# Graph kernel: edges stored densely by source chunk, a send stage of 17 whole-chunk tiles, blocks for the convolutions copied by SyncE, and counting with paired digits

## The chip, the cores and the metric

One Trainium2 chip, one core. The metric is device time in microseconds of the whole program. The core has TensorE (PE), VectorE (DVE), ScalarE (ACT), GpSimd (POOL) and SyncE (SP), 16 DMA engines, and queues for DMA transfers; here SP, ACT and POOL issue them.

## The reference

A graph of N = 3125 nodes with 32 features and E = 50000 directed edges `src -> dst`, with three pseudo-coordinates per edge. Two residual layers: a graph attention layer with a GRU, then a spline convolution whose edge coordinates are first moved by a small network that is itself made of two spline convolutions.

```python
h = relu(layernorm(x))
# layer 0: 4 heads, softmax of leaky_relu(el[src] + er[dst]) over the edges of each dst,
#          weighted sum of feat[src] per dst, GRU cell, elu
x = x + gat_gru(h, src, dst)
h = relu(layernorm(x))
# layer 1: row = src, col = dst; every edge reads 8 of 125 kernel matrices (degree-1 B-spline)
h1 = elu(spline_conv(ones, src, dst, basis, idx, stn1_w, stn1_b))   # mean over the edges of each src
h2 = elu(spline_conv(h1,   src, dst, basis, idx, stn2_w, stn2_b))
t  = elu(h2 @ stn3_w + stn3_b) @ stn4_w + stn4_b
new_pseudo = clip(pseudo + t[dst] - t[src], 0, 1)
x = x + spline_conv(h, src, dst, basis2, idx2, conv_w, conv_b)
```

## The kernel before

The nodes are cut into 25 chunks of 126 nodes (`NC`, `CN`), a chunk into 21 blocks of 6 nodes (`BPC`, `NB`). The edges are kept in two orders: by source block (tensor `slots` in DRAM, records of 8 floats, `SREC`) and by destination block (tensor `drows`). In both, a **section** is 128 edges of each of the 21 blocks of one chunk, so 2688 rows (`SROWS`), partly empty; a block has about 95 edges and each chunk takes one section here, 25 in all. The record in `slots` holds the place of the source node in its block (0 to 5), the node index of the destination, the edge's row in `drows`, the three coordinates and two numbers on the destination.

The program is a row of stages with a barrier between them; in each, every engine runs its own instruction stream, and semaphores order them by hand.

- **Sort** (`build_sort`). SP loads `src`, `dst` and the coordinates, 392 edges on each of 127 partitions. Counting: for each of 14 groups of 28 columns, first of the source, then of the destination, DVE writes one-hots of the block number's two digits (`oh_lo`, 75 values, `oh_hi`, 7 values, layout digit by edge: the 28 edges are innermost) and PE multiplies them per column, `oh_lo[h][:, :, t]` as weights, into a histogram. ACT copies it out. In the second half DVE also does seven scans (`running_counts`) and 56 counts within a column (`same_before`) between groups. Then a chain of small DVE and PE steps makes the first section of each chunk, `sect` and `sect_count`; ACT fills the last, rarely used sections of the two tensors with empty rows. Then 14 ranked pairs of groups: DVE and PE work out the row of each edge, and POOL writes the records with 392 indirect DMAs of 128 rows into `slots`. POOL begins when ACT's fill has landed.
- **Send** (`build_send`), a loop over 25 sections. SP loads the section's `slot` tile (`load_slots`). DVE makes the one-hot of the 6 nodes of each block, and the spline basis `bas` of each edge (three groups of 7 blocks). PE transposes the one-hot, spreads the chunk's node table over the edges (three matmuls of 259 columns), and multiplies `bas` by the one-hot for each block (21 matmuls of 6 columns, `t1`). POOL sends each edge's table row to `drows` with 21 indirect DMAs of 128 rows. DVE may write a send buffer (`load`, `posd`) again when its DMAs of the section before have landed. At the end SP writes `h1rows`.
- **Mid** (`build_mid`): attention over `drows` and the second convolution over `slots`; **nodes**: GRU and node work; **last**: the third convolution over `slots`. Mid and last load a section of `slots` with SP, and POOL gathers 525 tiles of rows in each.

SP's stream of the send stage is short: after the first loads, each turn of its loop waits for `slot_used` and issues one load.

Of the kernel before, what the change touches and what calls it, by code (L numbers as in the profile page):

```python
# [8 lines left out]
I32 = mybir.dt.int32  # L9
# [23 lines left out]
GB, NGR = 7, 3  # L33

# [5 lines left out]
GT = 28  # L40
NG = ET // GT
# [186 lines left out]
def build_sort(nc, a, k_nodes, src, dst, attr, sect, sect_count, slots_dram, drows_dram, rows_dram, ident):  # L228


    with ExitStack() as ctx:
# [14 lines left out]
        lo16 = [sb(f"lo16{k}", [EP, ET], BF16) for k in range(2)]  # L246
        hi = [sb(f"hi{k}", [EP, ET], BF16) for k in range(2)]
# [3 lines left out]
        iota_f = sb("iota_f", [P, LO], F32)  # L251
        iota_t = sb("iota_t", [EP, LO, GT], BF16)
# [5 lines left out]
        empty_s = sb("empty_s", [P, BPC, SREC], F32)  # L258
        empty_d = sb("empty_d", [P, BPC, DREC], F32)
        oh_lo = [sb(f"oh_lo{h}", [EP, LO, GT], BF16) for h in range(2)]  # L260
        oh_hi = [sb(f"oh_hi{h}", [EP, HI, GT], BF16) for h in range(2)]
# [3 lines left out]
        cmax = sb("cmax", [LO, 2], F32)  # L265
        crow = sb("crow", [1, 2, LO], F32)
        sq = sb("sq", [1, 2, NC], F32)
        scum = sb("scum", [1, 2, NC], F32)
        sbase = sb("sbase", [1, 2, NC], F32)
        sbase3 = sb("sbase3", [1, 2, LO], F32)  # L270
        zero_row = sb("zero_row", [1, NC], F32)
        basecol = sb("basecol", [LO, 2], F32)
        cumcol = sb("cumcol", [NC, 2], F32)
        past = [sb(f"past{k}", [NC, MAXSEC], F32) for k in range(2)]
        scount = sb("scount", [1, 4], F32)
# [27 lines left out]
        rowT_out = [sem(f"rowT_out{a}") for a in range(4)]  # L303
# [3 lines left out]
        zeros_set = sem("zeros_set")  # L307
        cmax_set = sem("cmax_set")
# [13 lines left out]
        sec_step = sem("sec_step")  # L322
# [4 lines left out]
        def bcast_rows(a, g, parts):  # L327

            return rows_dram[a:a + 1, bass.ds(g * (GT * EP), GT * EP)].to_broadcast([parts, GT * EP])

        @block.sync
        def _(sp):
# [6 lines left out]
            for k, keys in enumerate((src, dst)):  # L339
                sp.dma_start(key_i[k][0:FULL, :], keys[0:FULL * ET].rearrange("(p t) -> p t", p=FULL))\  # L340
                  .then_inc(edges_in[k], 16)
                sp.dma_start(key_i[k][FULL:EP, 0:REST], keys[FULL * ET:E].rearrange("(p t) -> p t", p=1))\
                  .then_inc(edges_in[k], 16)
            sp.dma_start(attr_sb[0:FULL, :, :], attr[0:FULL * ET, :].rearrange("(p t) d -> p t d", p=FULL))\
              .then_inc(edges_in[2], 16)
            sp.dma_start(attr_sb[FULL:EP, 0:REST, :], attr[FULL * ET:E, :].rearrange("(p t) d -> p t d", p=1))\
              .then_inc(edges_in[2], 16)
            for a in range(4):
                sp.wait_ge(rowT_set, a + 1)
                sp.dma_start(rows_dram[a, :].rearrange("(q r x) -> r q x", q=4, x=EP),  # L350
                             rowT[:, a, :].rearrange("r (q x) -> r q x", q=4)).then_inc(rowT_out[a], 16)
            for a in range(4):
                sp.wait_ge(rowT_out[a], 16)
            for h in range(2):
                load_rows(h, h)
            sp.wait_ge(empties_set, 5)
            sp.dma_start(slots_dram[0:FIXED * SROWS, :].rearrange("(s p b) w -> p s (b w)", p=P, b=BPC),
                         empty_s[:, :, :].rearrange("p b w -> p (b w)").unsqueeze(1)
                         .to_broadcast([P, FIXED, BPC * SREC])).then_inc(tables_empty, 16)
# [3 lines left out]
            prep_sync(sp)  # L363
            with sp.Fori(1, NG // 2) as i:
                for h in range(2):
                    sp.wait_ge(rows_used, i * 2 + (h - 1))
                    load_rows(i * 2 + h, h)

        @block.scalar
        def _(act):  # L370

# [15 lines left out]
            with act.Fori(FIXED, upto) as s:  # L387
                act.dma_start(slots_dram[bass.ds(s * SROWS, SROWS), :].rearrange("(p b) w -> p (b w)", b=BPC),
                              empty_s[:, :, :].rearrange("p b w -> p (b w)")).then_inc(more_empty, 16)
                act.dma_start(drows_dram[bass.ds(s * SROWS, SROWS), :].rearrange("(p b) w -> p (b w)", b=BPC),  # L390
                              empty_d[:, :, :].rearrange("p b w -> p (b w)")).then_inc(more_empty, 16)
                act.wait_ge(more_empty, (s - (FIXED - 1)) * 32)
# [4 lines left out]
        def _(pool):  # L397
# [12 lines left out]
            nc.gpsimd.iota(iota_f[:, :], pattern=[[1, LO]], base=0, channel_multiplier=0,  # L410
# [5 lines left out]
            nc.gpsimd.memset(ones[:, :], 1.0).then_inc(consts_set, 1)  # L416
            nc.gpsimd.memset(empty_s[:, :, :], 0.0).then_inc(empties_set, 1)
# [6 lines left out]
            nc.gpsimd.memset(empty_s[:, :, 2:3].bitcast(I32), 1 << 28).then_inc(empties_set, 1)  # L424
            nc.gpsimd.memset(zero_row[:, :], 0.0).then_inc(zeros_set, 1)
# [7 lines left out]
            with pool.Fori(0, NG // 2) as i:  # L433
                for h in range(2):
                    pool.wait_ge(rec_set, i * 2 + (h + 1))
                    pool.nop(nofuse=True)
                    for t in range(GT):
                        nc.gpsimd.indirect_dma_start(  # L438
                            slots_dram[:, :], bass.IndirectOffsetOnAxis(ap=srow[h][:, t:t + 1], axis=0),
                            rec[h][:, t, :], None, bounds_check=MAXSEC * SROWS - 1, oob_is_err=False)\  # L440
# [5 lines left out]
        def _(pe):  # L446
# [20 lines left out]
            for k in range(2):  # L467
                last = nc.tensor.transpose(bank[0][0:1, k * P:k * P + LO], cmax[:, k:k + 1], ident[0:LO, 0:LO])
            last.then_inc(cmax_turned, 1)
            pe.wait_ge(sec_set, 1)  # L470
            for k in range(2):
                nc.tensor.matmul(bank[1][0:LO, k:k + 1], sbase3[0:1, k, :], ones[0:1, 0:1], start=True, stop=True)
                last = nc.tensor.matmul(bank[1][0:NC, 4 + k:5 + k], scum[0:1, k, :], ones[0:1, 0:1],
                                        start=True, stop=True)
            last.then_inc(sec_turned, 1)
            pe.wait_ge(past_set, 1)
            for k in range(2):
                last = nc.tensor.matmul(bank[2 + k][0:1, 0:MAXSEC], ones[0:NC, 0:1], past[k][:, :],
                                        start=True, stop=True)
            last.then_inc(past_summed, 1)  # L480
# [15 lines left out]
        def _(dve):  # L496
# [3 lines left out]
            def floor_div(out, x, d, link=link):  # L500
# [4 lines left out]
            link(nc.vector.tensor_copy(iota_t[:, :, :],  # L505
                                       iota_f[0:EP, 0:LO].unsqueeze(2).to_broadcast([EP, LO, GT])))
            for k in range(2):
# [5 lines left out]
                link(nc.vector.tensor_scalar(hi[k][:, :], bc[k][:, :], MAGIC, -MAGIC, ALU.add, ALU.add))  # L513
# [3 lines left out]
                link(nc.vector.tensor_copy(lo16[k][:, :], lo[k][:, :]))  # L517
# [13 lines left out]
            def places_in_chunk(k):  # L531
# [1581 lines left out]
```

## Time and profile before

| | |
|---|---|
| median of 3 runs | 3169.8 us (3168.26 to 3172.79) |
| the profiled execution: own time, span | 3175.91 us, 3174.1 us |
| mean granted TensorE clock | 0.817 |
| busy: PE, DVE, ACT, POOL | 61%, 55%, 17%, 63% |
| sort, 0 to 709.7 us | counting to 138, POOL's scatters from 172 |
| send, 709.7 to 1417 us | 525 scatters of POOL |
| mid 1417 to 2323, nodes to 2456, last to the end | |

The shares are means over stages with different limits, so each stage is read by itself. The clock is the share of full speed at which TensorE ran. Times of stages are read from the first and last instructions in the trace.

### The profile page before, as it was taken

Reading aid. Unit: us, or ns where it says so; the run is one execution under the profiler, and the core shown is the slowest. Engines: PE = TensorE matmul, PEld = TensorE weight load, DVE = VectorE, ACT = ScalarE, POOL = GpSimd, SP = SyncE. Lnnn points to the kernel's source line nnn. Section 1 sums busy time; section 2 is a strip of 40 time slices with the busy share of each in tenths; the row PEclk is TensorE's granted clock in tenths of the full one; section 3 lists DMA queues with packets and bytes.
Section 4 is the critical chain, followed back from the end, with each engine's and each line's share of the span. In section 5 each row is a group of like instructions: output and inputs, shape, how many; then the busy total and the mean of one; then the engine's idle time right before and its main releaser. Section 6 shows DMA issues by size and latency. Waiting matters only on the chain. (4 is left out here: it accounts for less than half of the span.)

```text
span 3174.1 us, 44495 instructions
## 1 busy us (share of the span) xinstructions
PE 1921.7 (61%) x12429; PEld 1479.7 (47%) x12429; DVE 1753.1 (55%) x5731; ACT 534.6 (17%) x1466; POOL 1995.4 (63%) x2002
## 2 busy tenths in 40 slices
PE   7810000135444444427999999999985566666666
PEld 7710000034444443324665667777764455554555
DVE  4797666713333333336667666656547565666564
ACT  0000000010000000002232232233211222222221
POOL 0067777767777777768666656556300777777774
PEclk9999999995555555558999999999965787788887
DMA  4332222001000000011211212111200111111111
GB/s 157 110 120 84 88 88 85 4 6 40 15 14 15 15 14 14 14 33 45 55 43 44 53 32 53 43 42 43 46 8 6 18 17 18 17 17 17 18 18 14
DMA packets 111352, 125.74 MB, mean 40 GB/s; under 512 B 56587, under 2 KB 86586, under 8 KB 111163
## 3 DMA queue, kind: packets, MB, share of 16 engines
q1 hardware_dynamic: 48056, 88.31, 8.9%
q0 software_dynamic: 62944, 36.28, 7.2%
q10 hardware_dynamic: 288, 0.49, 0.1%
q14 instruction: 47, 0.39, 0.0%
q8 instruction: 17, 0.28, 0.0%
HBM read 99.76 MB, written 27.73 MB: 40 GB/s over the span
## 5 line engine op out<-in xcount | busy, mean ns | idle before, releaser
L1236 POOL DMA_INDIRECT mid_rows<-h1rows,next_index x525 | 531.7, 1013 | 320.3 <-issue 165.0
L1890 POOL DMA_INDIRECT last_rows<-node,next_index x525 | 520.0, 990 | 293.4 <-issue 287.6
L893 POOL DMA_INDIRECT drows<-load,posd x525 | 527.8, 1005 | 168.4 <-issue 159.5
L438 POOL DMA_INDIRECT slots<-rec,srow x392 | 399.3, 1019 | 298.0 <-issue 298.0
L1311 PE MATMUL mid_bank<-mid_sums,w 125*64 125x126 f32 x3200 | 456.7, 470 | 7.4 <-ACT mid_sums L1274 7.4
L1952 PE MATMUL last_bank<-last_mixed,last_bas 128*125 128x192 f32 x1050 | 291.1, 452 | 251.2 <-DVEq L2032 251.2
L953 PE MATMUL send_bank<-oh,bas 128*126 128x6 f32 x1050 | 224.6, 353 | 314.8 <-DVE bas L1029 314.8
L1952 PEld LDWEIGHTS last_bank<-last_mixed,last_bas 128*125 128x125 f32 x1050 | 260.5, 273 | 281.7 <-issue 254.3
L1300 PE MATMUL mid_bank<-mid_mixed,mid_bas 128*125 128x384 f32 x1050 | 355.4, 495 | 53.0 <-DVEq L1405 53.0
L1311 PEld LDWEIGHTS mid_bank<-mid_sums,w 125*64 125x64 f32 x3200 | 320.9, 164 | 136.8 <-ACT mid_sums L1274 15.4
L953 PEld LDWEIGHTS send_bank<-oh,bas 128*126 128x126 f32 x1050 | 223.0, 332 | 332.4 <-issue 331.3
L1274 ACT COPY mid_sums<-mid_bank 125x384 f32<-125x384 f32 x525 | 251.6, 479 | 340.4 <-PE mid_bank L1300 338.9
L486 PE MATMUL sort_bank<-pg_hi,hist 75*128 75x7 bf16 x784 | 43.7, 168 | 404.8 <-DVEq L639 404.8
L1300 PEld LDWEIGHTS mid_bank<-mid_mixed,mid_bas 128*125 128x125 f32 x1050 | 196.7, 191 | 191.5 <-DVEq L1405 49.4
L1107 DVE TENSOR_TENSOR mid_mixed<-mid_oh,mid_rows 128x384 f32<-128x384 f32 x525 | 252.8, 551 | 28.0 <-DMA mid_rows<-h1rows,next_index 28.0
L1920 ACT COPY last_sums<-last_bank 125x192 f32<-125x192 f32 x525 | 167.5, 319 | 498.7 <-PE last_bank L1952 495.3
L486 PEld LDWEIGHTS sort_bank<-pg_hi,hist 75*128 75x128 bf16 x784 | 42.5, 104 | 407.4 <-DVEq L639 407.4
L545 DVE SCALAR_TENSOR_TENSOR blkrow<-blkrow,blk_g,ltri 128x128 f16<-128x128 f16 x728 | 200.9, 344 | 0.9
L1015 DVE COPY load<-slot 128x7 f32<-128x7 f32 x75 | 12.9, 173 | 321.3 <-DMA drows<-load,posd 321.3
L1964 PE MATMUL last_bank<-last_sums,w 125*32 125x126 f32 x1600 | 138.2, 527 | 10.2 <-ACT last_sums L1920 10.2
L1107 DVE TENSOR_TENSOR last_mixed<-last_oh,last_rows 128x384 f32<-128x384 f32 (+1 forms) x300 | 132.3, 503 | 2.6
L462 PEld LDWEIGHTS sort_bank<-oh_hi,oh_lo 128*75 128x75 bf16 x784 | 112.4, 242 | 0.5 <-DVE oh_hi L527 0.5
(303 smaller groups left out, 2293.5 us busy)
## 6 DMA issues: line engine op xcount, KB each, us to landing
blkrow<-key_rows SPq DMA_DIRECT2D x28, 896.0 KB, 7.9
drow<-drows SPq DMA_DIRECT2D x26, 798.0 KB
lorow<-key_rows SPq DMA_DIRECT2D x28, 525.0 KB, 9.6
drows<-empty_d SPq DMA_DIRECT2D x1, 10773.0 KB, 53.3
drows<-load,posd POOLq DMA_INDIRECT x525, 2.2
mid_rows<-h1rows,next_index POOLq DMA_INDIRECT x525, 2.6
last_rows<-node,next_index POOLq DMA_INDIRECT x525, 2.5
slots<-rec,srow POOLq DMA_INDIRECT x392
```

The lines of the kernel that those rows point to most:

```text
L438: nc.gpsimd.indirect_dma_start(slots_dram[:, :], bass.IndirectOffsetOnAxis(ap=srow[h][:, t:t + 1], axis=0), rec[h][:, t, :], None, bounds_ ...
L545: return nc.vector.scalar_tensor_tensor(row, row, block, ltri[:, :], ALU.is_equal, ALU.mult, accum_out=in_tile[k][:, t:t + 1])
L893: nc.gpsimd.indirect_dma_start(drows_dram[:, :], bass.IndirectOffsetOnAxis(ap=posd[g][:, b:b + 1], axis=0), load[g][:, b, :], None, bounds ...
L953: last = nc.tensor.matmul(bank[4][0:K + 1, b * NB:(b + 1) * NB], bas[g][:, b - g * GB, :], oh[:, b, :], start=True, stop=True)
L1107: last = nc.vector.tensor_tensor(t.mixed[g][:, b:b + n, :, :], t.oh[:, g * GB + b:g * GB + b + n, :].unsqueeze(3).to_broadcast([P, n, NB, ...
L1236: nc.gpsimd.indirect_dma_start(rows[g][:, b, :], None, h1_dram[:, :], bass.IndirectOffsetOnAxis(ap=t.index[g][:, b:b + 1], axis=0)).then_i ...
L1274: nc.scalar.copy(t.sums[:, b * NB:(b + 1) * NB, :].rearrange("k n f -> k (n f)"), bank[b % 3][0:K, 0:NB * HID]).then_inc(sum_set, 1)
L1300: nc.tensor.matmul(bank[b % 3][0:K, 0:NB * HID], t.bas[g][:, b - g * GB, :], t.mixed[g][:, b - g * GB, :, :].rearrange("p j f -> p (j f)") ...
L1311: last = nc.tensor.matmul(bank[3][at:at + HID, 0:CN], k.w[0:K, i, :], t.sums[:, :, i], start=(i < 2), stop=(i >= HID - 2))
L1890: nc.gpsimd.indirect_dma_start(rows[g][:, b, :], None, node3_dram[:, :], bass.IndirectOffsetOnAxis(ap=t.index[g][:, b:b + 1], axis=0)).the ...
L1920: nc.scalar.copy(t.sums[:, b * NB:(b + 1) * NB, :].rearrange("k n f -> k (n f)"), bank[b % 3][0:K, 0:NB * FEAT]).then_inc(sum_set, 1)
L1952: nc.tensor.matmul(bank[b % 3][0:K, 0:NB * FEAT], t.bas[g][:, b - g * GB, :], t.mixed[g][:, b - g * GB, :, :].rearrange("p j f -> p (j f)" ...
```

## The change

1. **Dense edges.** The sort writes the records into a new DRAM tensor `edges`, for each chunk one block after the other without gaps; a chunk starts at a multiple of 17 x 128 = 2176 rows (`DROWS`). The record holds the source node's index instead of its place in the block. The first row of each block goes to `starts_row` in DRAM. The chain after counting also makes `dense_sect` (chunk of each dense section), `walk` (chunk, and row offset, of each padded section) and `secbase` (first node of a section's chunk, on all partitions). In mid and last, DVE takes the node within the chunk by a subtraction (`node_in_chunk`) before its one-hot, one operation more per section in mid and two in last.
2. **Send** takes 17 tiles of 128 edges per section, 25 sections here, groups of 6, 6 and 5 tiles. The one-hot covers the chunk's 126 nodes: 17 transposes, 17 spreading matmuls of 37 columns, 17 matmuls of `bas` by one-hot that accumulate 126 columns. POOL's scatters fall from 525 to 425.
3. **Copies.** SP makes the padded `slots` that mid and last read: for each padded section 21 DMAs of 128 rows of 32 bytes from `edges` (DRAM) to `slots` (DRAM), the first row read from the tile `starts` into a register before each (`pad_blocks`). There are 26 calls: one before the loop, 24 in it, one behind it. SP waits in each turn until the copies of all turns before have landed (`copied`).
4. **Counting.** The digits are kept twice side by side (`lo16`, `hi16`), and the one-hots are laid out edge by digit, 76 and 8 digits innermost, written in pairs; PE's weights `oh_lo[h][:, t, 0:LO]` are then contiguous.
5. Smaller: ACT loads `dst` and the coordinates while SP loads `src`; the fill of `edges` is 5.0 MB (that of `slots` was 2.27 MB); ACT's extra fill covers `drows` alone; the place of a source in its chunk is no longer worked out.

The core of the diff:

```diff
@@ build_sort: one-hots (DVE) and histogram (PE)
-                nc.vector.tensor_tensor(oh_lo[h][:, :, :], iota_t[:, :, :],
-                                        lo16[k][:, at].unsqueeze(1).to_broadcast([EP, LO, GT]), ALU.is_equal)
-                nc.vector.tensor_tensor(oh_hi[h][:, :, :], iota_t[:, 0:HI, :],
-                                        hi[k][:, at].unsqueeze(1).to_broadcast([EP, HI, GT]), ALU.is_equal)\
-                    .then_inc(lohi_set, 1)
+                for out, n, digit in ((oh_lo[h], LOE, lo16[k]), (oh_hi[h], HIE, hi16[k])):
+                    last = nc.vector.tensor_tensor(
+                        out[:, :, :].rearrange("e t (l u) -> e t l u", u=2),
+                        iota_t[:, 0:n].rearrange("e (l u) -> e l u", u=2).unsqueeze(1).to_broadcast([EP, GT, n // 2, 2]),
+                        digit[:, at, :].unsqueeze(2).to_broadcast([EP, GT, n // 2, 2]), ALU.is_equal)
+                last.then_inc(lohi_set, 1)
-                                                    oh_lo[h][:, :, t], oh_hi[h][:, :, t], start=True, stop=True)
+                                                    oh_lo[h][:, t, 0:LO], oh_hi[h][:, t, 0:HI], start=True, stop=True)
@@ build_send: SP
+            def pad_blocks(s):
+                c = sp.value_load(k.walk[0:1, 0, bass.ds(s, 1)], min_val=0, max_val=NC)
+                layer = sp.value_load(k.walk[0:1, 1, bass.ds(s, 1)], min_val=0, max_val=(E // P + 1) * P)
+                for b in range(BPC):
+                    first = sp.value_load(starts[0:1, bass.ds(c * BPC + b, 1)], min_val=0, max_val=MAXD * DROWS)
+                    sp.dma_start(slots_dram[bass.ds(s * SROWS, SROWS), :].rearrange("(p b) w -> b p w", b=BPC)[b, :, :],
+                                 edges_dram[bass.ds(first + layer, P), :]).then_inc(copied, 16)
+
+            pad_blocks(0)
+            sp.wait_ge(copied, BPC * 16)
             with sp.Fori(1, sections) as s:
                 sp.wait_ge(slot_used, s)
+                sp.nop(nofuse=True)
                 load_slots(s)
+                sp.wait_ge(copied, s * (BPC * 16))
+                sp.nop(nofuse=True)
+                pad_blocks(s)
+            with sp.Fori(sections, padded + 1) as s:
+                sp.wait_ge(copied, s * (BPC * 16))
+                sp.nop(nofuse=True)
+                pad_blocks(s)
+            sp.wait_ge(copied, padded * (BPC * 16) + BPC * 16)
             sp.wait_ge(h1_set, 1)
@@ build_send: PE
-                for g in range(NGR):
-                    for b in range(g * GB, (g + 1) * GB):
-                        last = nc.tensor.matmul(bank[4][0:K + 1, b * NB:(b + 1) * NB], bas[g][:, b - g * GB, :],
-                                                oh[:, b, :], start=True, stop=True)
+                for g, (t0, t1) in enumerate(SEND_GROUPS):
+                    for t in range(t0, t1):
+                        last = nc.tensor.matmul(bank[5][0:K + 1, 0:CN], bas[:, t, :], oh[:, t, :],
+                                                start=(t == 0), stop=(t == DT - 1))
```

SP's stream in the send loop before is a load of the tile `slot`, with the register work that forms its address (ISA), and the loop's end; the DMA behind it is the write of `h1rows`:

```order
L862 UNCONDITIONAL_BRANCH
L842 ISA
L842 DMA slot<-slots 128x168
L862 REGISTER_ALU
L862 COMPARE_AND_BRANCH
L866 DMA h1rows<-v 126x25x64
```

In the changed kernel the same place, from the loop's first row to the copy of the second block (TENSOR_LOAD reads a number from a tile into a register):

```order
L971 UNCONDITIONAL_BRANCH
L936 ISA
L936 DMA slot<-edges 128x136
L975 REGISTER_ALU
L960 ISA
L960 TENSOR_LOAD walk
L960 ISA x2
L961 ISA
L961 TENSOR_LOAD walk
L961 ISA x2
...
L963 ISA
L963 TENSOR_LOAD starts
L963 ISA x2
L964 ISA
L964 DMA slots<-edges 128x8
```

The last five rows stand 21 times in each turn, one behind the other. The rows of a turn go from 3 and the loop's end to more than 110, and a register load stands between each two DMAs.

PE's section of the send loop before, from the transpose of the one-hot to the last matmul, `t` being the tile `t1`:

```order
L938 MATMUL send_bank<-ident,oh 126x128
L942 ISA
L944 REGISTER_ALU
L945 MATMUL send_bank<-bd,ohT 128x259
...
L953 MATMUL send_bank<-oh,bas 126x6 x21
L959 MATMUL send_bank<-w,t 126x65
```

In the changed kernel, its section without the register rows (groups of tiles follow each other, four transposes at a time):

```order
L1068 MATMUL send_bank<-ident,oh 126x128 x4
...
L1077 MATMUL send_bank<-table,ohT 128x37 x6
...
L1077 MATMUL send_bank<-table,ohT 128x37 x5
L1085 MATMUL send_bank<-oh,bas 126x126 x17
L1091 MATMUL send_bank<-w,t 126x65
```

What was one transpose, three wide matmuls and 21 narrow ones is now 17 transposes, 17 matmuls of 37 columns and 17 of 126.

## Rows read from the trace of the kernel before

**Rows 1.** Windows by stage: length, busy us (count) per engine, PEclk, DMA share, GB/s.
```profile
core 0: us, PE busy (x) PEld busy (x) DVE busy (x) ACT busy (x) POOL busy (x), PEclk, DMA share, GB/s
735.00:1380.00 645.00, 307.89 (x1211) 273.18 (x1211) 220.71 (x694) 39.52 (x119) 494.07 (x496) 0.50 0.07 14
1417.00:2323.00 906.00, 865.92 (x5524) 576.48 (x5524) 562.22 (x1277) 266.84 (x626) 542.32 (x526) 0.98 0.18 45
2456.00:3174.00 718.00, 446.00 (x2778) 361.67 (x2778) 420.44 (x1333) 182.31 (x626) 519.97 (x525) 0.79 0.14 17
```
**Rows 2.** POOL's group in send, by line: busy us, mean ns; idle before, releaser.
```profile
L893 POOL DMA_INDIRECT drows<-load,posd x525 | 527.8, 1005 | 168.4 <-issue 159.5
```
**Rows 3.** Timeline of DVE in send: start, duration, one section's first rows.
```profile
930.68 0.17 DVE L1015 COPY load<-slot 128x7 f32<-128x7 f32 x1 [8.69 <-DMA drows<-load,posd]
...
958.09 0.17 DVE L1015 COPY load<-slot 128x7 f32<-128x7 f32 x1 [8.70 <-DMA drows<-load,posd]
```
**Rows 4.** Timeline of PE in send, one section.
```profile
911.83 5.05 PE L953 MATMUL send_bank<-oh,bas 128*126 128x6 f32 x23
...
917.71 0.45 PE L938 MATMUL send_bank<-ident,oh 128*126 128x128 f32 x1
918.77 2.95 PE L945 MATMUL send_bank<-bd,ohT 126*128 126x259 f32 x6 [0.61 <-DVE bd L1005]
```
**Rows 5.** Register loads by tile `sect_count`: ns min/median/max, first and last start.
```profile
L846 SPq TENSOR_LOAD <-sect_count x1: 472/472/472, 709.8 to 709.8; - x1
...
L1180 SPq TENSOR_LOAD <-sect_count x1: 278/278/278, 1418.1 to 1418.1; - x1
...
L1181 SPq TENSOR_LOAD <-sect_count x1: 271/271/271, 1418.7 to 1418.7; - x1
```
**Rows 6.** Timeline of SP: DMAs in a sort loop turn, and at stage starts.
```profile
186.34 0.36 SPq L335 DMA_DIRECT2D blkrow<-key_rows  x1
186.88 0.33 SPq L336 DMA_DIRECT2D lorow<-key_rows  x1
...
710.58 0.36 SPq L842 DMA_DIRECT2D slot<-slots  x1
...
715.06 0.57 SPq L860 DMA_DIRECT2D b<-in_L_gnn_stn_b_dram  x1
...
1393.53 0.35 SPq L866 DMA_DIRECT2D h1rows<-v  x1
...
1419.23 0.40 SPq L1194 DMA_DIRECT2D drow<-drows  x1
```
**Rows 7.** Groups of counting by line, PE and DVE: first half, then second.
```profile
L462 PE MATMUL sort_bank<-oh_hi,oh_lo 128*75 128x7 bf16 x397 | 57.1, 286 | 0.1
...
L525 DVE TENSOR_TENSOR oh_lo<-iota_t,lo 128x2100 bf16<-128x2100 bf16 x14 | 17.5, 1252 | 30.0 <-PE sort_bank L462 30.0
L527 DVE TENSOR_TENSOR oh_hi<-iota_t,hi 128x196 bf16<-128x196 bf16 x15 | 3.8, 254 | 0.0
...
L545 DVE SCALAR_TENSOR_TENSOR blkrow<-blkrow,blk,ltri 128x128 f16<-128x128 f16 x56 | 15.8, 347 | 0.0
L539 DVE TENSOR_TENSOR_SCAN pref<-hist,zeros 75x392 f32<-75x392 f32 x7 | 6.8, 965 | 2.9 <-ACT hist L378 2.9
```
**Rows 8.** Timeline from counting's end to POOL's first scatter.
```profile
138.29 6.17 DVE L539 TENSOR_TENSOR_SCAN pref<-hist,zeros 75x392 f32<-75x392 f32 x7 [4.94 <-ACT hist L378]
...
146.25 0.18 DVE L587 TENSOR_SCALAR sq<-sq 1x50 f32<-1x50 f32 x1
146.46 0.18 DVE L501 TENSOR_SCALAR sq<-sq 1x50 f32<-1x50 f32 x1
...
150.13 0.89 DVE L609 TENSOR_SCALAR past<-iota_s,cumcol 25x417 f32<-25x417 f32 x2
...
156.54 1.20 DVE L616 TENSOR_SCALAR sect<-sort_bank 1x417 int32<-1x417 f32 x2
...
172.44 1.18 POOL L438 DMA_INDIRECT slots<-rec,srow  x1 [166.21 <-issue]
```
**Rows 9.** DMA issues: KB each, median us from issue to landing.
```profile
slot<-slots SPq DMA_DIRECT2D x25, 84.0 KB, 1.9
```

More of the change, by code:

```diff
@@ L302, in build_sort @@
         rowT_set = sem("rowT_set")
-        rowT_out = [sem(f"rowT_out{a}") for a in range(4)]
+        rowT_out = sem("rowT_out")
         lohi_set = sem("lohi_set")
@@ L596, in _ @@
+            link(last)
+            link(nc.vector.tensor_tensor(sbase[:, :, :], scum[:, :, :], sq[:, :, :], ALU.subtract))
+            for at, k, rows in ((0, 2, DROWS), (1, 1, P)):
+                last = nc.vector.tensor_scalar(
+                    sbase3[:, at, :].rearrange("o (c l) -> o c l", l=LPC),
+                    sbase[:, k, :].unsqueeze(2).to_broadcast([1, NC, LPC]), float(rows), None, ALU.mult)
+            link(last)
             dve.sem_inc(sec_set, 1)
+            link(nc.vector.tensor_tensor_scan(upto_h[:, :], total[:, :], zeros[:, 0:HI], 0.0, ALU.add, ALU.add))
@@ L606, in _ @@
             link(nc.vector.tensor_copy(basecol[:, :], bank[1][0:LO, 0:2]))
-            link(nc.vector.tensor_copy(cumcol[:, :], bank[1][0:NC, 4:6]))
-            for k in range(2):
+            link(nc.vector.tensor_scalar(first[:, :], upto_h[:, :], basecol[:, 0:1], None, ALU.add))
+            link(nc.vector.tensor_copy(firsts[:, :], first[:, :]))
+            dve.sem_inc(start_step, 1)
+            link(nc.vector.tensor_copy(cumcol[:, :], bank[1][0:NC, 4:8]))
+            for k in range(3):
                 link(nc.vector.tensor_scalar(past[k][:, :], iota_s[:, :], cumcol[:, k:k + 1], None, ALU.is_ge))
@@ L662, in rank_group @@
                     link(nc.vector.tensor_scalar(row21[k][:, :], bc[k][:, bass.ds(g * GT, GT)], 1.0, None, ALU.mult))
-                    link(nc.vector.scalar_tensor_tensor(row21[k][:, :], before[k][:, :], float(BPC), row21[k][:, :],
-                                                        ALU.mult, ALU.add))
-                if not first:
+                    link(nc.vector.scalar_tensor_tensor(row21[k][:, :], before[k][:, :], 1.0 if k == 0 else float(BPC),
+                                                        row21[k][:, :], ALU.mult, ALU.add))
+                if not opening:
                     dve.wait_ge(rec_out[h], i * (GT * 16))
@@ L680, in _ @@
             for h in range(2):
-                rank_group(h, 0, h, first=True, counted=h == 0, between=section_chunks if h == 0 else None)
+                rank_group(h, 0, h, opening=True, counted=h == 0, between=section_chunks if h == 0 else None)
             with dve.Fori(1, NG // 2) as i:
@@ L807, in build_send, with groups_of @@
         e1 = sb("e1", [CN, NC, HID])
+        NT4 = -(-DT // 4)
+        def groups_of(i):
+            return next(g + 1 for g, (_, end) in enumerate(SEND_GROUPS) if min(4 * i + 4, DT) <= end)
         bank = [ctx.enter_context(nc.psum_tensor(f"send_bank{i}", [P, 512], F32)) for i in range(8)]
@@ L891, in send @@
                     pool.nop(nofuse=True)
-                    for b in range(GB):
+                    for b in range(t1 - t0):
                         nc.gpsimd.indirect_dma_start(
@@ L933, in _ @@
             pe.wait_ge(w1_in, 32)
-            sections = pe.value_load(k.sect_count[0:1, 0:1], min_val=NC, max_val=MAXSEC - 2)
+            sections = pe.value_load(k.sect_count[0:1, 4:5], min_val=NC, max_val=MAXD)
             def section(s, first):
-                pe.wait_ge(oh_set, s + 1)
-                nc.tensor.transpose(bank[0][0:CN, 0:P], oh[:, :, :].rearrange("p b j -> p (b j)"), k.ident[:, :])\
-                    .then_inc(ohT_done, 1)
-                pe.wait_ge(ohT_set, s + 1)
-                for g in range(NGR):
-                    pe.wait_ge(bd_set, s * NGR + (g + 1))
+                for i in range(NT4):
+                    pe.wait_ge(oh_set, s * NGR + groups_of(i))
+                    if i >= 2:
+                        pe.wait_ge(ohT_set, s * NT4 + (i - 1))
+                    elif not first:
+                        pe.wait_ge(ohT_set, s * NT4)
+                    for t in range(4 * i, min(4 * i + 4, DT)):
+                        last = nc.tensor.transpose(bank[i % 2][0:CN, (t - 4 * i) * P:(t - 4 * i + 1) * P], oh[:, t, :],
+                                                   k.ident[:, :])
+                    last.then_inc(ohT_done, 1)
+                pe.wait_ge(table_set, s + 1)
+                for g, (t0, t1) in enumerate(SEND_GROUPS):
+                    pe.wait_ge(ohT_set, s * NT4 + (t1 + 3) // 4)
@@ L977, in _ @@
                     last = nc.vector.memset(k.pieces[:, row, at:at + 1], odd)
-            for g in range(NGR):
-                last = nc.vector.memset(bas[g][:, :, K:K + 1], 1.0)
+            last = nc.vector.memset(bas[:, :, K:K + 1], 1.0)
             link(nc.vector.memset(acc[:, :, :], 0.0))
```

390 lines of the change are left out of this document (242 added, 148 removed).

## The prediction

> **What bounds the kernel now.** I began with the windows by stage [rows 1]. In mid PE is busy for 866 of 906 us: PE bounds it. In last POOL is busy for 520 us in 525 gathers, and with a gap behind each it works through the whole stage. In send POOL is busy for 494 of 645 us, and the group of its scatters [rows 2] shows what ends its idle time: 160 of 168 us is "issue", so it waits for nobody. Its pitch is (527.8 + 168.4) / 525 = 1.33 us; in the undisturbed loop DVE's copy into a send buffer, which waits for POOL's DMAs, comes every 958.09 - 930.68 = 27.4 us [rows 3]. The send stage lasts from 709.7 to 1417.2 us, 707.5 us. PE stands at half of its full clock there (0.50 in [rows 1]) and is busy for 48%. SP has one load per section to issue.
>
> In counting PE is the bound: L462 is busy for all of 57 us, 397 matmuls at 57.1 / 397 = 0.144 us, so 28 of them make a group of 4.0 us, and DVE's 30 us of idle time in 14 groups is ended by PE [rows 7]. DVE's own work on a group is 1.25 + 0.25 us. Counting ends with the scans at 138.3, and POOL's first scatter starts 34.1 us behind that [rows 8]. POOL then runs to the end of the sort, so whatever moves its start moves the whole rest.
>
> **The change part by part.**
>
> *Counting, -40 us before the chain.* The weights of the matmuls become contiguous. The trace has no matmul of 75 contiguous bf16 columns; the bounds are 0.144 us (nothing gained) and nothing (PE hidden behind DVE). I take a price below DVE's, since the element step of 28 is the one thing in these 0.144 us that I can name, and it goes. DVE then sets the pace. With 1.5 us, and 0.35 us that I allow for passing a buffer between two engines, a group takes 1.85 us: 14 groups 26 us. In the second half DVE also has 7 scans of 0.97 us and 56 counts; 15.8 us of them overlap, and they take about 0.27 us each at their start-to-start pitch, so 14 x 1.5 + 6.8 + 15.3 = 43 us. Before, 28 x 4.0 = 112 us; now 26 + 43 = 69, or 43 us less. Start of the one-hots: ACT and SP load the two key arrays at once, so the first is not there alone; I take 3 us later. That gives -40. What could take this away: the paired form of the one-hot may run at half rate, and then DVE needs about 2.8 us per group, and 28 x 2.8 + 22 = 100 us leaves a gain of 9 us.
>
> The row has 2100 elements in 1.25 us, 1.7 per ns, with both operands of 16 bits and the innermost step 1 or 0 [rows 7]. The Trainium skill ("VectorE: DVE Perf Modes", section "Mode 2×_1P — pack two bf16 into one 32-bit read") asks for 16-bit types, a step of 1 and aligned pairs for two results per cycle. The new innermost runs are pairs, which fits it; by a strict reading, which wants long runs, the sum would be -9 in place of -40. No run here shows a run of two yet.
>
> *The chain behind it, +6.5 us.* A dozen more small operations at a pitch of 0.21 us (146.25 to 146.46), 2.5 us; four more of 417 elements, 0.45 us (0.89 for two) to 0.6 us (1.20 for two) each, 2.1; two copies of section bases and one more trip to PE and back, 1.9 [rows 8]. POOL's start: -40 + 6.5 = **-34 us** (from -42, with less lost at the start and in the chain, to 0, with the one-hots at half rate and both losses full). The 5 MB fill of `edges` is out before: it has until the first scatter near 138.
>
> *Send: POOL's part, and what it uncovers.* 17 scatters at 1.28 us (27.4 us over 21 is 1.30) would be 22 us in place of 27.4, -137 us over 25 sections if nothing else took its place. Something does: SP.
>
> Per block SP has five rows: form an address, load a register, two rows on it, form the second address, issue a DMA. The price of a DMA with a computed address is 186.88 - 186.34 = 0.54 us from start to start [rows 6]. The price of a load has two bounds: two loads behind each other, from 1418.1 to the DMA at 1419.23, 0.565 us each; and one alone, from 709.8 to the DMA at 710.58, 0.78 us [rows 5, 6]. Here each load stands alone between two DMAs, so I lean to the middle, 0.62, and add 0.09 for forming the load's address, which no row shows apart (0 to 0.15). **1.25 us per block**; bounds 1.10 and 1.47. The Trainium skill ("DMA: Bandwidth & Descriptors", section "Latency and other measured facts") gives a register load a floor of about 600 ns, and says that the compiler unrolls four to spread it. By an unspread 0.60 the block would be 1.23 us; by a quarter of it 0.78. The order shows one load before each DMA, which speaks against the second.
>
> One turn of SP's loop is then 21 x 1.25 = 26.2, two loads of `walk` 1.3, the load of the tile 0.55, the loop, two semaphores and nops 0.7, and the wait for the last copy's landing: 1.9 us [rows 9] less what is issued behind it, 0.95. Sum **29.7 us**, against POOL's 22 and today's 27.4. SP becomes the bound. Its waits are chained: the load of the next section's tile stands behind the 21 copies on the queue, so DVE, PE and POOL all get their section at SP's pace.
>
> The stage: first load 0.8, nine DMAs 5.1 (710.58 to 715.63), one more load 0.6, the first set of copies 27.5, its landing 1.9, one DMA 0.35, in sum 36.3. Then 24 turns x 29.7 = 713. Then the last set 28.2, landing 1.9, the write of `h1rows` and its landing about 6, in sum 36. Together 785, against 707.5: **+78 us**. By the lower bound of the block price (26.5 us a turn) the stage takes 702, -5; by the upper (34.4) 906, +198.
>
> *PE in send.* 21 matmuls of 6 columns go at 2 x 5.05 / 23 = 0.44 us, one of 259 at 2.95 / 3 = 0.98, a transpose at 0.45 [rows 4]. For 17 of each kind, with 126 columns between 0.45 and 0.70: 24 to 30 us a section at half clock. That is near SP's turn but under it, and a PE that busy had 0.98 of full clock in mid [rows 1], so I expect it to rise rather than to bind. DVE's wider one-hot (2142 elements) stays hidden: DVE is busy for 34% of send.
>
> *Mid and last, +1 us.* One or two subtractions per section lie behind PE's 866 us and POOL's gathers; without that cover 75 x 0.25 us would be 19 us.
>
> *Copies and the DMA engines.* 21 x 128 rows of 32 bytes a section; a scatter of 128 rows costs little, since the engines are busy for 0.07 of the stage [rows 1], so I add nothing.
>
> **Sum**: -34 + 78 + 1 = +45. The profiled execution had 3175.9 us, 6 us above the median; on the median's basis 3169.8 + 45 = **3215 us**.
>
> **The rivals.**
>
> *SP is quicker than its rows (the other side).* If a load is hidden behind the DMA before it, a block costs under 1.0 us, a turn under 24.5 us, and POOL or PE leads at 22 to 24 us: stage 24 x 23 + 64 = 616, -91; with the sort -34 that is 3045. Half way, at a turn of 26.5 (1.10 a block), 3170 - 34 - 5 = 3131. The point that decides is 785 - 44 = 741 us for the stage, a turn of 27.9, a block of 1.16 us. For it: 1.10 is the lower bound of the rows. Against: at 1.10 no address for the load is formed at all.
>
> *SP is slower, or the copies land late.* At 1.47 us a block: 3170 + 198 - 33 = 3335. If 32-byte rows from DRAM to DRAM took 5 us to land and SP sat through it, 3 us a turn more, 3290. For it: the loop waits for every landing. Against: 1.9 us for the tile.
>
> *PE binds at half clock.* 30 us plus 2 us for a one-hot that waits for the section before: 24 x 32 + 72 = 840, +132: 3270. Against it speaks the clock of mid.
>
> *Counting gains nothing much.* -3 in place of -34: 3246.
>
> **How the numbers follow.** SP sets the pace near its rows 0.53 (3180 to 3270, centre 3215); SP quicker 0.27 (3040 to 3163); SP slower or late landings 0.10; PE at half clock 0.05; counting's gain missing 0.05. A measurement here tells 0.2%, 6.3 us, from no change. Of the quicker case nearly all is faster; the seam between it and the first, and a little of both, is "same" 0.07. So faster 0.26, same 0.07, slower 0.67. The range: 3110 leaves 0.08 below it, 3300 leaves 0.10 above it. The likeliest case alone would be 3180 to 3270.
>
> **What would show it.** Right: in send POOL idle per section rises and is ended by the buffers (`load_set`), SP issues a copy every 1.2 to 1.3 us without a pause, the section period is near 30 us, the scans start near 98 us and POOL's first scatter near 138. Wrong: copies at a pitch of about 1.0 us, with SP waiting for `slot_used`; POOL back to back at 22 us a section; or a group of one-hots of 2.7 us in counting.

## The result: slower by 6%, and the profile after

The changed kernel takes 3363.64 us (3360.05 to 3369.77, 4 runs) against 3169.24 us: a ratio of 1.0613, 95% interval 1.0593 to 1.0634. The prediction of 3215 us had the direction right; the time lies above its range of 3110 to 3300. The profiled execution took 3360.28 us, its span 3358.5 us. That is 184.4 us more than the span of before, ten less than the difference of the medians, because the profiled execution of before stood above its median and this one below.

Where the 184.4 us come from is read from SP's DMAs that open the stages. In the timeline of SP after (start, duration; lines of the changed kernel), the first load of send and the first of mid:

```profile
670.50 0.37 SPq L936 DMA_DIRECT2D slot<-edges  x1
...
1607.70 0.44 SPq L1340 DMA_DIRECT2D drow<-drows  x1
```

In [rows 6] they stand at 710.58 and 1419.23. The sort is 40.1 us shorter; send takes 937.2 us in place of 708.7, 228.5 us longer; the rest is 4.1 us shorter. The sum is +184.3, which is the 184.4 but for rounding.

The windows by stage (columns as in [rows 1]): counting, send, mid, last.

```profile
30.00:100.00 70.00, 55.83 (x790) 54.06 (x788) 64.08 (x183) 10.16 (x31) 0.00 (x0) 1.00 0.86 276
...
712.00:1560.00 848.00, 383.33 (x2088) 355.43 (x2088) 233.99 (x728) 93.89 (x221) 398.16 (x406) 0.62 0.09 13
...
1606.00:2510.00 904.00, 865.61 (x5524) 544.53 (x5524) 567.40 (x1301) 267.15 (x626) 551.77 (x526) 0.98 0.18 45
...
2640.00:3358.00 718.00, 451.19 (x2778) 362.97 (x2778) 429.38 (x1384) 181.72 (x626) 517.35 (x525) 0.76 0.14 18
```

Mid and last keep their lengths (904 and 718 us, before 906 and 718). In send no engine of the four is busy for half of the time: POOL 398 of 848 us, where it was 494 of 645. POOL's group by line (as in [rows 2]), and below it what DVE waits for (us in total, times, longest):

```profile
L1014 POOL DMA_INDIRECT drows<-load,posd x425 | 417.3, 982 | 474.9 <-ACT load L1039 354.6
```

```profile
DVE node L1130 <- DMA slot<-edges: 601.6, 24, 31.6
```

POOL's busy time has fallen by 110 us (from 527.8 to 417.3), but its idle time has risen from 168 to 475 us, and most of it is now a wait, for ACT's copy into the send buffer. ACT waits for PE, PE for DVE, and DVE for the load of the section's tile: 602 us in 24 sections. That load is SP's, and in SP's timeline it stands between two sets of copies:

```profile
1000.22 31.61 SPq L964 DMA_DIRECT2D slots<-edges  x21
1032.55 0.34 SPq L936 DMA_DIRECT2D slot<-edges  x1
1035.63 31.62 SPq L964 DMA_DIRECT2D slots<-edges  x21
```

A turn takes 1035.63 - 1000.22 = 35.4 us, before 27.4 us [rows 3]. From the first copy's start to the last one's end it is 31.62 us; with an issue of 0.53 us that is a pitch of (31.62 - 0.53) / 20 = **1.555 us a block**. The rows of the load and of the copy by source line (ns min/median/max; FUSED_REGOPS and MOVE are register work):

```profile
L963 SPq TENSOR_LOAD <-starts x546: 262/268/312, 678.0 to 1597.5; - x182
```

```profile
L964 SPq MOVE slots<-edges x1071: 29/29/38, 678.6 to 1598.4; - x179
L964 SPq FUSED_REGOPS  x546: 50/136/162, 678.5 to 1598.1; - x182
L964 SPq DMA_DIRECT2D slots<-edges x546: 514/527/3901, 678.7 to 1598.4; - x182
```

The waits of SP in send say that it hardly waits for the copies to land, 7.1 us in 23 turns:

```profile
SPq L976 <- DMA slots<-edges: 7.1, 23, 0.5
```

### The profile page after: what moved, and what is told of

It reads as the page before. It is cut to its first block and busy times, and to the rows that moved or that the text cites. A ratio compares the mean times of both kernels' runs of the same rounds, so it can differ in the third digit from the quotient of the medians.

```text
span 3358.5 us, 51515 instructions
## 1 busy us (share of the span) xinstructions
PE 1952.8 (58%) x13344; PEld 1478.5 (44%) x13344; DVE 1774.7 (53%) x5845; ACT 587.1 (17%) x1566; POOL 1894.0 (56%) x1908
## 5 line engine op out<-in xcount | busy, mean ns | idle before, releaser
L1382 POOL DMA_INDIRECT mid_rows<-h1rows,next_index x525 | 541.1, 1031 | 341.7 <-issue 198.1
L1014 POOL DMA_INDIRECT drows<-load,posd x425 | 417.3, 982 | 474.9 <-ACT load L1039 354.6
L476 POOL DMA_INDIRECT edges<-rec,srow x392 | 400.4, 1021 | 255.8 <-issue 128.3
L1068 PE MATMUL send_bank<-ident,oh 128*126 128x128 f32 x425 | 102.2, 425 | 507.7 <-DVE oh L1133 507.5
L1457 PEld LDWEIGHTS mid_bank<-mid_sums,w 125*64 125x64 f32 x3200 | 289.6, 164 | 169.9 <-ACT mid_sums L1420 15.4
L1068 PEld LDWEIGHTS send_bank<-ident,oh 128*126 128x126 f32 x425 | 77.4, 213 | 529.4 <-issue 462.3
L1034 ACT COPY ohT<-send_bank 126x512 f32<-126x512 f32 (+1 forms) x125 | 62.8, 523 | 550.8 <-PE send_bank L1068 550.6
L1085 PE MATMUL send_bank<-oh,bas 128*126 128x126 f32 x850 | 150.6, 360 | 0.0
L1085 PEld LDWEIGHTS send_bank<-oh,bas 128*126 128x126 f32 x850 | 147.5, 276 | 0.0
```

The costliest lines, as they stand in the source:

```text
L476: nc.gpsimd.indirect_dma_start(edges_dram[:, :], bass.IndirectOffsetOnAxis(ap=srow[h][:, t:t + 1], axis=0), rec[h][:, t, :], None, bounds_ ...
L1014: nc.gpsimd.indirect_dma_start(drows_dram[:, :], bass.IndirectOffsetOnAxis(ap=posd[g][:, b:b + 1], axis=0), load[g][:, b, :], None, bounds ...
L1068: last = nc.tensor.transpose(bank[i % 2][0:CN, (t - 4 * i) * P:(t - 4 * i + 1) * P], oh[:, t, :], k.ident[:, :])
L1085: last = nc.tensor.matmul(bank[5][0:K + 1, 0:CN], bas[:, t, :], oh[:, t, :], start=(t == 0), stop=(t == DT - 1))
L1382: nc.gpsimd.indirect_dma_start(rows[g][:, b, :], None, h1_dram[:, :], bass.IndirectOffsetOnAxis(ap=t.index[g][:, b:b + 1], axis=0)).then_i ...
L1457: last = nc.tensor.matmul(bank[3][at:at + HID, 0:CN], k.w[0:K, i, :], t.sums[:, :, i], start=(i < 2), stop=(i >= HID - 2))
```

## The experiments

Theory A: SP's instruction stream, 21 loads and 21 copies for each of 26 sets, sets the length of send. Its rivals: B, the movement or landing of the 32-byte rows; C, PE's new matmuls; D, the order of SP's queue, the tile's load behind the copies. In four runs (one load, one copy, rows together, fixed rows) the copied blocks get other rows than their own, as their expectations say. That does not touch the comparison: from mid's first load (`drow<-drows`) to the end, the two kernels and all ten runs take between 1750.8 and 1755.2 us, so what sets them apart lies ahead of mid. Most runs were made once; where a run has a range, it is given.

### One register load per section

```diff
-                for b in range(BPC):
-                    first = sp.value_load(starts[0:1, bass.ds(c * BPC + b, 1)], min_val=0, max_val=MAXD * DROWS)
...
-                                 edges_dram[bass.ds(first + layer, P), :]).then_inc(copied, 16)
+                first = sp.value_load(starts[0:1, bass.ds(c * BPC, 1)], min_val=0, max_val=MAXD * DROWS)
+                for b in range(BPC):
...
+                                 edges_dram[bass.ds(first + layer + b * 96, P), :]).then_inc(copied, 16)
```

> All 21 copies of a section stay, with 128 rows of 32 bytes each, but the row number is loaded into a register once per section instead of 21 times; each block starts 96 rows behind the last, so the edges that reach a block are not its own. Theory A (SP's instruction stream sets send's pace: 1.54 us per block in the changed kernel, of which load, check and address are about 0.65): a block takes 0.85 to 0.95 us, a turn 21 x 0.9 + 3.9 = 23 us instead of 35.4, the stage loses 26 x 12.5 = 320 us: about 3040 us. Theory B (the copies' own movement or landing, 32-byte rows from DRAM to DRAM, sets the pace, and SP would wait for them): no change, 3350 to 3370 us. Theory C (PE's new matmuls set the pace): no change.

3016.66 us in one run, 347 us under the changed kernel. All 546 copies with their 32-byte rows are still there, so B and C fall. SP's timeline, POOL's group in the window from 720 to 1200 us, and a wait of SP in send, for DVE to give the tile `slot` free:

```profile
919.49 16.49 SPq L964 DMA_DIRECT2D slots<-edges  x21
939.54 0.34 SPq L936 DMA_DIRECT2D slot<-edges  x1
942.38 16.49 SPq L964 DMA_DIRECT2D slots<-edges  x21
```

```profile
L1014 POOL DMA_INDIRECT drows<-load,posd x364 | 370.3, 1017 | 110.9 <-issue 101.7 <-ACT load L1039 7.3 <-DVE posd L1148 1.8
```

```profile
SPq L973 <- DVEq L1170: 44.0, 18, 2.9
```

POOL waits for almost nobody again, and a section takes 942.38 - 919.49 = 22.9 us. A block without its load has a pitch of (16.49 - 0.52) / 20 = 0.80 us, so load and check cost 1.555 - 0.80 = 0.755 us. The expectation had 0.85 to 0.95 us for the block, and the time came out 23 us under its 3040. SP now has time to spare: it waits for the tile in 18 turns, 2.4 us on average.

### One copy per section

The 21 copies become one of 2688 rows.

> One copy of 2688 rows per section instead of 21 of 128, so SP has almost nothing to issue; the blocks in the padded tensor are not their own. Theory A: POOL sets the pace, 17 x 1.28 = 21.8 us a section; the stage is 14 + 25 x 21.8 + 12 = 571 us instead of 936: about 3000 us. Theory C (PE sets the pace): a section stays above 26 us, over 3100 us.

3009.25 us. SP's load of the tile:

```profile
930.67 0.34 SPq L936 DMA_DIRECT2D slot<-edges  x1
...
953.40 0.34 SPq L936 DMA_DIRECT2D slot<-edges  x1
```

It comes every 22.7 us: POOL's pace, a little above the 21.8 us that I had expected. The time is 7 us under that of the last run, which is no more than the five runs of the shared version below differ among themselves. So this is about what the stage can give with 17 scatters a section, and PE is not in the way.

### Copies into rows that lie together

As the run with one load per section; against it only the destination changes:

```diff
-                    sp.dma_start(slots_dram[bass.ds(s * SROWS, SROWS), :].rearrange("(p b) w -> b p w", b=BPC)[b, :, :],
+                    sp.dma_start(slots_dram[bass.ds(s * SROWS + b * P, P), :],
```

> As the run with one load per section, but each of the 21 copies writes 128 rows that lie behind each other (4 KB in one piece) instead of one row in every 21st. Theory A1 (the issue of 0.53 us per copy is paid for the 128 separate pieces of the destination): the issue falls towards the 0.35 us of a load of a tile, a block to 0.7 us, and POOL sets the pace: 3000 to 3010 us. Theory A2 (it is paid for a copy with computed addresses on both sides): the issue stays near 0.53 us, and the time is that of the run with one load.

3013.40 us. The copy's issue in that run, and the packets of the hardware queue, first in the run with one load, then in this one:

```profile
L964 SPq DMA_DIRECT2D slots<-edges x546: 517/521/906, 679.2 to 1248.9; - x182
```

```profile
q1 hardware_dynamic: 131250, 92.03, 10.9%
q1 hardware_dynamic: 70098, 92.03, 10.0%
```

The bytes are the same and the packets 61152 fewer, 112 for each of the 546 copies: a copy of 4 KB goes in 16 pieces of 256 bytes instead of 128 of 32. The issue stays at 0.52 us. A1 falls: the number of pieces is not what it is paid for.

### Counting alone

The kernel before with the digits in pairs, the one-hots laid out edge by digit, and nothing else (the lines of the diff on counting in the section on the change, with the tiles' shapes).

> The kernel before with the counting change alone: digits in pairs, one-hots laid out edge by digit, contiguous weights. Theory: counting loses 28 x 4.0 - (14 x 1.87 + 7 x 2.5 + 7 x 3.55) = 44 us, and POOL's first scatter moves by as much: 3125 to 3130 us. Rival (the gain comes from loading the two key arrays on two queues, or POOL's start is held by the fill of the tables): above 3145 us.

3126.18 us (3121.26 to 3126.77, 4 runs), ratio 0.986, interval 0.9844 to 0.9877: 43 us faster, as expected, and far outside the runs' spread. Its scans and its first scatter, in the timelines of DVE and of POOL:

```profile
94.73 6.17 DVE L542 TENSOR_TENSOR_SCAN pref<-hist,zeros 75x392 f32<-75x392 f32 x7 [0.46 <-ACT hist L380]
```

```profile
128.61 1.17 POOL L440 DMA_INDIRECT slots<-rec,srow  x1 [122.42 <-issue]
```

Both have moved by 43.6 and 43.8 us against [rows 8]. The gain does not come from the two queues, since this run keeps all loads on SP.

### Seven row numbers per load, with and without the check

```diff
+                for b0 in range(0, BPC, 7):
+                    _, firsts7 = nc.values_load_multi_w_load_instructions(
+                        starts[0:1, bass.ds(c * BPC + b0, 7)], engines=(mybir.EngineType.SP,), min_val=0,
+                        max_val=MAXD * DROWS)
+                    for j, first in enumerate(firsts7):
...
+                        max_val=MAXD * DROWS, skip_runtime_bounds_check_because="rows come from the sort's table")
```

> The changed kernel with three register loads of seven row numbers each instead of 21 of one, the check of each number kept (one check is two rows per number). Everything is computed. Theory A with the price in the load itself (about 0.4 us of the 0.75 that a load costs a block): a block takes 1.54 - 0.40 = 1.1 us, a turn 27 us, the time 3364 - 25 x 8 = 3150 to 3170 us. Theory A with the price in the check (0.4 us or more): a block above 1.25 us, above 3210 us. Theory D (the order of the queue, below): as theory A.

> As the last, without the check of the numbers. Everything is computed. Theory A: a block is 0.785 us (measured with one load per section) plus a seventh of a load, a turn 21 x 0.83 + 4 = 21.5 us, just under POOL's 22.7 us a section; the time is that of the run with one load per section, 3015 to 3030 us. Rival (a load of seven costs as much as seven loads): a block stays above 1.2 us, above 3180 us.

3246.74 us in one run with the check; 3104.21 us without (3099.25 to 3105.88, 4 runs; ratio to the kernel before 0.979, interval 0.9773 to 0.9806). Both are some 80 us above what theory A gave with the prices that I had put in. The time with the check falls where its expectation had put a check of 0.4 us or more, but the load's row in the run without the check gives another reason:

```profile
L963 SPq TENSOR_LOAD <-starts x78: 925/1468/1540, 679.2 to 1336.0; - x78
```

A load of seven numbers takes 1.47 us, one of one 0.27: 0.21 us a number, so it saves a fifth of the load's own time and not six sevenths. SP's timeline there:

```profile
910.86 0.34 SPq L936 DMA_DIRECT2D slot<-edges  x1
915.07 20.43 SPq L967 DMA_DIRECT2D slots<-edges  x21
936.21 0.34 SPq L936 DMA_DIRECT2D slot<-edges  x1
```

A turn is 25.4 us, still above POOL's 22.7, so SP is still the bound, by less. The two runs differ by the check alone, two rows per number, and by 142 us: 26 sets of 5.5 us, 0.26 us for each number.

### The tile's load on ACT's queue

SP keeps the copies, ACT issues `load_slots` at the head of its section.

> The changed kernel with the load of the section's tile issued by ACT, so that it no longer stands behind SP's 21 copies. Everything is computed. Theory A (SP's whole stream of 26 sets must be issued before the stage can end): POOL's scatters close up to 23 to 26 us a section and end near 1300 us, but the stage still ends with the copies, 26 x (32.3 + 1.8) = 887 us and 8 us before and behind: 3310 to 3340 us. Theory D (only the order counts: the tile waits behind the copies, and the copies themselves would find room): 3000 to 3060 us.

3360.39 us: no gain, though POOL now follows its own pace. POOL's group from 720 to 1200 us and its last scatter, SP's copies, and SP's wait for their landing:

```profile
L1011 POOL DMA_INDIRECT drows<-load,posd x360 | 367.3, 1020 | 128.9 <-issue 102.6 <-ACT load L1045 23.6 <-DVE posd L1154 2.7
...
1266.38 0.97 POOL L1011 DMA_INDIRECT drows<-load,posd  x1 [0.30 <-issue]
```

```profile
900.86 88.83 SPq L964 DMA_DIRECT2D slots<-edges  x54
...
1479.48 118.03 SPq L964 DMA_DIRECT2D slots<-edges  x71
1598.93 0.39 SPq L982 DMA_DIRECT2D h1rows<-v  x1
```

```profile
SPq L973 <- DMA slots<-edges: 24.4, 23, 1.3
```

Between 720 and 1200 us POOL makes 360 scatters, about as many as the 364 in the run with one load, and is done at 1267. SP's last copies end at 1597.5 all the same. D falls: it is the length of SP's stream, not the place of the load in it. The time is 20 us above the upper end of theory A, which had taken 1.3 us off each turn for the load. They do not come off: SP now waits 24.4 us for the landing of its copies, where it waited 7.1, so the load of the tile had stood in the shadow of that landing, and the 26 sets take the same 920 us from the first copy to the last.

### Copies from fixed rows

The copies take their source from a constant row, with no load; the destination is still computed.

> The 21 copies of a section take their rows from fixed places of the edges, without a load per block; the blocks in the padded tensor are not their own. The destination is still computed, once per block. Theory A3 (the issue of 0.52 us instead of 0.35 is paid for a second computed address): the issue falls to 0.33 to 0.40 us, the copies' pitch to 0.40 to 0.55 us. Theory A4 (it is paid for a copy from DRAM to DRAM): 0.5 us and more. The time is POOL's in both cases, 3005 to 3020 us.

3012.00 us. The rows of the copy, and a set of copies:

```profile
L963 SPq DMA_DIRECT2D slots<-edges x546: 518/518/6205, 675.8 to 1241.0; - x182
L963 SPq FUSED_REGOPS  x525: 37/37/51, 700.8 to 1240.9; - x175
...
916.15 14.59 SPq L963 DMA_DIRECT2D slots<-edges  x21
```

The issue stays at 0.52 us, so A3 falls too. The pitch is (14.59 - 0.52) / 20 = 0.70 us, so a second computed address costs the other copies 0.10 us and lies outside the issue. Of the differences to the tile's load (0.34 us) that theories A1 to A4 name, what is left is that both sides of the copy lie in DRAM; a store of a tile to DRAM takes 0.35 us in [rows 6]. That is an argument by exclusion, since no run makes the same copy into a tile. And loads into tiles can have a long issue too. One of those ahead of the first copies of the changed kernel:

```profile
674.87 0.57 SPq L954 DMA_DIRECT2D b<-in_L_gnn_stn_b_dram  x1
```

So what the 0.52 us is paid for stays open.

### No check, one number per load

> The changed kernel, 21 loads per section, with the check of the loaded row number left out and nothing else. Everything is computed. Theory A with the prices read so far (block 1.54 us, of which the check 0.25): a block takes 1.29 us, a turn 35.4 - 5.3 = 30.1 us, 26 sets less 5.3 us each: 3364 - 137 = 3225 us, give or take 10. Rival (the check runs beside the load's latency and costs nothing): 3350 us or more.

3212.74 us in one run. Its sets of copies:

```profile
920.56 26.02 SPq L966 DMA_DIRECT2D slots<-edges  x21
947.36 0.35 SPq L936 DMA_DIRECT2D slot<-edges  x1
950.45 19.45 SPq L966 DMA_DIRECT2D slots<-edges  x16
```

The pitch is (26.02 - 0.53) / 20 = 1.275 us and a turn takes 950.45 - 920.56 = 29.9 us, as expected (1.29 and 30.1); the time is 12 us under the expected 3225. So of the block's 1.555 us the check is 0.28, the load with its address 0.475, and the copy with its address 0.80.

### The copies shared by SP and ACT

16 blocks of each section on SP in two loads of eight numbers, 5 on ACT in one load of five, between its copies into the send buffers and its wait for `t1`; no check.

```diff
+        SP_BLOCKS, ACT_BLOCKS = ((0, 8), (8, 16)), ((16, BPC),)
...
+                pad(s)
                 act.wait_ge(t1_done, s + 1)
```

> Best version so far: seven or eight row numbers per load, no check, and the 21 copies of a section shared, 16 issued by SP and 5 by ACT, which waits for PE at that point. Everything is computed. Theory A: SP's turn is 16 x 0.84 + 2 x 1.7 + 3.0 = 20 us and ACT has 6.5 us of copies in a section, so POOL leads at 22.7 us a section: 3010 to 3025 us, some 0.952 of the kernel before. Rival (the copies' own traffic, or ACT held up, becomes the bound): 3060 us or more.

3013.91 us (3010.88 to 3018.02, 5 runs), ratio to the kernel before 0.9503, interval 0.949 to 0.9516: 157 us faster than before and 350 us faster than the changed kernel. It is within the 3010 to 3025 us expected, and the fastest version that was run with the whole computation. A turn, the loads of eight numbers on SP, and POOL's group:

```profile
913.41 0.34 SPq L955 DMA_DIRECT2D slot<-edges  x1
917.44 15.28 SPq L944 DMA_DIRECT2D slots<-edges  x16
935.66 0.34 SPq L955 DMA_DIRECT2D slot<-edges  x1
...
L940 SPq TENSOR_LOAD <-starts x52: 529/1672/1730, 676.4 to 1236.3; - x52
```

```profile
L1026 POOL DMA_INDIRECT drows<-load,posd x361 | 371.4, 1029 | 110.1 <-issue 100.3 <-ACT load L1056 7.0 <-DVE posd L1178 2.7
```

## Why the prediction was wrong, point by point

**What bounds send: right.** SP's turn took POOL's place as the bound, as the likeliest case said, and all waits of the others lead to SP's load of the tile. The runs with one load per section and with ACT's load of the tile separate it from the copies' movement, from PE and from the queue's order. POOL's saving was real: 22.7 us a section once SP is out of the way (predicted 22).

**The price of a block: the step that failed.** "The price of a DMA with a computed address is 186.88 - 186.34 = 0.54 us" was taken from loads of a tile from DRAM. The copies are from DRAM to DRAM, and their pitch, without any load, is 0.80 us: an issue of 0.52 us in place of 0.33 to 0.36, some 0.16 us, and 0.10 us for the address of the other side, which the priced DMA does not have. That is 0.26 x 21 x 26 = 142 us. The load with its check was priced at 0.62 + 0.09 = 0.71 us and measured 0.755, 25 us in all. On the other side the rest of a turn was 35.4 - 21 x 1.555 = 2.7 us, not 3.5, because SP waits 0.3 us for landings and not 0.95: -19 us in 25 turns. These three make 148 of the 150.5 us by which send grew more (228.5) than the sum had it (78). The upper bound of 1.47 us a block was no bound, since 1.555 was measured: it widened the load, for which there were two rows, and left the copy at one price from rows of another kind. The rival "SP is slower" came near the time (3335) by way of the wrong half of the block; that nearness is luck. The other terms were off the other way and by less: the sort -40.1 where -34 was forecast, the rest -4.1 where it was +1.

**The register load and the rule on it.** The 0.60 us of the Trainium skill ("DMA: Bandwidth & Descriptors", section "Latency and other measured facts") fits neither part by itself: the load and its address took 0.475 us here, the load with its check 0.755. If several numbers in one load shared its cost, seven would have cost about what one does; the trace has 1.47 us for seven against 0.27 for one, so the sharing by which the prediction came to 0.78 us a block does not come from a load of several numbers here.

**Counting: right in the sum, in part by luck.** -34 us was forecast for POOL's first scatter; it moved from 172.44 [rows 8] to 134.72, -37.7. The scans started at 99.18 (forecast 98):

```profile
99.18 6.17 DVE L590 TENSOR_TENSOR_SCAN pref<-hist,zeros 75x392 f32<-75x392 f32 x7 [0.46 <-ACT hist L406]
```

The groups of counting between 25 and 60 us, PE and DVE by line:

```profile
L500 PE MATMUL sort_bank<-oh_hi,oh_lo 128*75 128x7 bf16 x408 | 27.5, 208 | 1.5 <-DVE oh_hi L573 1.5
...
L573 DVE TENSOR_TENSOR oh_lo<-iota_t,lo 128x2128 bf16<-128x2128 bf16 x15 | 19.0, 1267 | 4.7 <-PE sort_bank L500 4.3 <-DVE lo L564 0.2
L573 DVE TENSOR_TENSOR oh_hi<-iota_t,hi 128x224 bf16<-128x224 bf16 x15 | 4.0, 268 | 0.0
```

27.5 us for 408 matmuls are 0.067 us each, before 0.144 [rows 7], and 28 of them make 1.89 us, against 1.85 in the sum. PE is still a little slower than DVE's 1.5 us: I had put it below DVE, and the 0.35 us allowed for passing a buffer happened to make up for it, which is luck. The first of these matmuls started 6.3 us later (31.5, before 25.2), not 3, and from there to the scans counting took 67.7 us in place of 113.1, 45 less and not 43; the two errors nearly cancel. The one-hot in pairs kept its rate, 2128 elements in 1.27 us against 2100 in 1.25: runs of two are as fast as runs of 28. The condition that the Trainium skill states for two results per cycle ("VectorE: DVE Perf Modes", section "Mode 2×_1P — pack two bf16 into one 32-bit read") asks for no length of a run; the trace agrees, and the strict reading falls. The chain behind the scans cost less than forecast, 134.72 - 99.18 = 35.5 us against 34.1 and the 6.5 more that I had put in.

**PE in send: over-priced, without effect.** Its section (timeline, as in [rows 4]):

```profile
1000.22 3.98 PE L1068 MATMUL send_bank<-ident,oh 128*126 128x128 f32 x17 [21.05 <-DVE oh L1133]
1004.16 5.01 PE L1077 MATMUL send_bank<-table,ohT 126*128 126x37 f32 x34
1008.98 6.27 PE L1085 MATMUL send_bank<-oh,bas 128*126 128x126 f32 x34
1015.60 0.43 PE L1091 MATMUL send_bank<-w,t 126*126 126x65 f32 x2 [0.35 <-ACT t L1045]
...
1000.00:1016.00 16.00, 15.38 (x87) 14.21 (x87) 8.34 (x29) 3.78 (x9) 6.89 (x7) 0.68 0.08 10
```

15.8 us, not 24 to 30 (the prices given for the three kinds add up to 23 to 27). I had taken the duration of one transpose, 0.45 us, for its pitch; in a row of 17 it is 0.23 us. A part of the difference is the clock: it was 0.68 in these 16 us and 0.62 over the stage, before 0.50.

**Mid and last: right**, -4 us where +1 was forecast.

## What to carry to other kernels

Work that is moved from a busy engine to an idle queue has to be priced as that queue's instructions: here 100 scatters fewer saved 110 us of POOL, and 546 copies with a register load each cost SP 26 sets of 33 us. A price for an instruction is to be taken from a row of the same kind, source and destination in the same memories, and where there is none, that is the term whose bound must be wide. When such a queue turns out to be the bound, count its rows per item: leaving out a check, loading eight numbers at a time and giving a quarter of the items to another queue turned +6% into -5%.

## What the runs showed of the hardware that I had not expected

- SP's issue of the 4 KB copy from DRAM to DRAM takes 0.52 us, whether it has 128 pieces of 32 bytes or 16 of 256, and with a fixed or a computed source; the load of the tile `slot` from DRAM takes 0.34 us in the same loop. The cause of the difference is open.
- A register load of seven numbers takes 1.47 us (of eight 1.67, on SP), one of one 0.27: about 0.2 us for each number.
- The check of a loaded number costs SP 0.28 us (1.555 - 1.275), as much as the load's own row.
- A load of a tile behind the copies can cost SP's turn nothing: taken off the queue, its time came back as a wait for the copies' landing (24.4 us in place of 7.1).
